# Attention on one core: waits listed in another order, and each group of probability totals issued directly behind a product group

### What is the reference?

```python
B, n, N_HEADS, hd = 2, 2048, 16, 32
scores = jnp.einsum('bqhd,bkhd->bhqk', qh, kh) / np.float32(np.sqrt(hd))
bias = rel_table[_rel_bucket(n)]          # differs from a constant only near the diagonal
scores = scores + jnp.transpose(bias, (2, 0, 1))[None]
attn = jax.nn.softmax(scores, axis=-1)
ctxv = jnp.einsum('bhqk,bkhd->bqhd', attn, vh).reshape(Bb, n, hid)
```

### Which lines change?

On TensorE the total of four steps is issued at step 4f+7, right behind the product of the same step, where it was issued at step 4f+6 by itself; the last one of a pair moves from step 2 to step 3 of the next pair. ScalarE empties the bank of totals one step later. On all engines waits that come true early are put ahead of the one that comes true last, and the exponential of a tile with a band waits only for the band's add. The number and size of all matmuls, adds and copies is the same.

```diff
--- before.py
+++ after.py
@@ -1117,9 +1117,9 @@
 
             def product(n, u, d):
                 qc, kd = d // QD, d % QD
-                pe.wait_ge(exp_done, n * (2 * STEP) + (4 * d + 4 + E0) + START)
                 if kd == 0:
                     pe.wait_ge(av_taken, n * NQC + qc + START)
+                pe.wait_ge(exp_done, n * (2 * STEP) + (4 * d + 4 + E0) + START)
                 for i in range(4):
                     t, a = 2 * d + i // 2, i % 2
                     mm = pe.matmul(av[HD * i:HD * i + HD, :], v[:, u, t % QB, HD * a:HD * a + HD],
@@ -1128,9 +1128,9 @@
 
             def total(n, f):
                 qc, kf = f // QQ, f % QQ
-                pe.wait_ge(added, n * DUOS + (2 * f + 2 + A0) + START)
                 if kf == 0:
                     pe.wait_ge(sum_taken, n * NQC + qc + START)
+                pe.wait_ge(added, n * DUOS + (2 * f + 2 + A0) + START)
                 for i in range(4):
                     mm = pe.matmul(sums[HD * i:HD * i + HD, :], ones[:, :], pp[:, (2 * f + i // 2) % ADDED, i % 2, :],
                                    start=kf == 0, stop=kf == QQ - 1)
@@ -1147,12 +1147,12 @@
                             unit(*units[a])
                     if t == 1 and begun:
                         product(n - 1, (u - 1) % SETS, DUOS - 1)
-                    if t == 2 and begun:
-                        total(n - 1, QUADS - 1)
                     if t % 2 == 1 and t >= 3:
                         product(n, u, (t - 3) // 2)
-                    if t % 4 == 2 and t >= 6:
-                        total(n, (t - 6) // 4)
+                    if t == 3 and begun:
+                        total(n - 1, QUADS - 1)
+                    if t % 4 == 3 and t >= 7:
+                        total(n, (t - 7) // 4)
 
             pe.sem_inc(sum_mm, Q0)
             pe.sem_inc(av_mm, A0)
@@ -1173,34 +1173,35 @@
         @block.scalar
         def _(act):
             def take_products(n, qc):
+                act.wait_ge(cx_out[qc % 2], n * (32 * (NQC // 2)) + 32 * (qc // 2) + START)
                 act.wait_ge(av_mm, n * DUOS + ((qc + 1) * QD + A0) + START)
-                act.wait_ge(cx_out[qc % 2], n * (32 * (NQC // 2)) + 32 * (qc // 2) + START)
                 act.activation(cx[:, qc % 2, :], av, ACT.Copy).then_inc(av_taken, 1)
 
             def take_sums(n, qc):
+                act.wait_ge(sx_out[qc % 2], n * (64 * (NQC // 2)) + 64 * (qc // 2) + START)
                 act.wait_ge(sum_mm, n * QUADS + ((qc + 1) * QQ + Q0) + START)
-                act.wait_ge(sx_out[qc % 2], n * (64 * (NQC // 2)) + 64 * (qc // 2) + START)
                 act.activation(sx[:, qc % 2, :], sums, ACT.Copy).then_inc(sum_taken, 1)
 
             def pair(n, u):
                 for t in range(STEP):
                     for a in range(2):
-                        act.wait_ge(st_mm, n * (2 * STEP) + (2 * t + a + 1) + START)
-                        if segment(t):
-                            act.wait_ge(band_added, n * n_adds + (ADDS[t] + a + 1) + START)
                         if a == 0 and t % 2 == 0:
                             act.wait_ge(av_mm, n * DUOS + ((t - RING) // 2 + 1 + A0) + START)
                             act.wait_ge(added, n * DUOS + ((t - RING) // 2 + 1 + A0) + START)
+                        if segment(t):
+                            act.wait_ge(band_added, n * n_adds + (ADDS[t] + a + 1) + START)
+                        else:
+                            act.wait_ge(st_mm, n * (2 * STEP) + (2 * t + a + 1) + START)
                         act.activation(pe_ring[:, t % RING, a, :], st(u, t, a), ACT.Exp).then_inc(exp_done, 1)
                     begun = not isinstance(n, int) or n > 0
                     if t == 2 and begun:
                         take_products(n - 1, NQC - 1)
-                    if t == 3 and begun:
+                    if t == 4 and begun:
                         take_sums(n - 1, NQC - 1)
                     if t in TAKE_AT:
                         take_products(n, TAKE_AT[t])
-                    if t - 1 in TAKE_AT:
-                        take_sums(n, TAKE_AT[t - 1])
+                    if t - 2 in TAKE_AT:
+                        take_sums(n, TAKE_AT[t - 2])
 
             act.sem_inc(exp_done, E0)
             pair(0, 0)
@@ -1219,15 +1220,16 @@
                 out = mx[:, QB * a + qt, kc:kc + 1]
                 if e == 0:
                     dve.wait_ge(nm_done, n + START)
-                dve.wait_ge(unit_mm, n * UNITS + (e + 1) + START)
                 if 4 * kc <= qt + 1 and 4 * kc + 3 >= qt - 1:
                     at = PAD + kc * CH - (qt - 1) * P
                     dve.wait_ge(unit_max, n * UNITS + (e - 1 + U0) + START)
+                    dve.wait_ge(unit_mm, n * UNITS + (e + 1) + START)
                     dve.sem_inc(held, 1)
                     dve.tensor_tensor_reduce(out=trash[:, e % 2, :], in0=s1(u, e), in1=wide[:, u, a, at:at + CH],
                                              scale=1.0, scalar=-3.0e38, op0=ALU.add, op1=ALU.max,
                                              accum_out=out).then_inc(unit_max, 1)
                 else:
+                    dve.wait_ge(unit_mm, n * UNITS + (e + 1) + START)
                     dve.tensor_reduce(out, s1(u, e), AX.X, ALU.max).then_inc(unit_max, 1)
 
             def maxima(n):
@@ -1287,9 +1289,9 @@
         def _(pool):
             def pair(n):
                 for d in range(DUOS):
-                    pool.wait_ge(exp_done, n * (2 * STEP) + (4 * d + 4 + E0) + START)
                     if d % 2 == 0:
                         pool.wait_ge(sum_mm, n * QUADS + ((d - ADDED) // 2 + 1 + Q0) + START)
+                    pool.wait_ge(exp_done, n * (2 * STEP) + (4 * d + 4 + E0) + START)
                     pool.tensor_tensor(pp[:, d % ADDED, :, :], pe_ring[:, 2 * d % RING, :, :],
                                        pe_ring[:, (2 * d + 1) % RING, :, :], ALU.add).then_inc(added, 1)
```

### What did one profiled run look like?

The page is one execution under the profiler, slowest core; times in us unless marked ns, Lnnn a source line. Parts: engine busy times, 40 slices in busy tenths (PEclk is TensorE's granted clock), DMA queues, the critical chain, the costliest instruction groups (busy, mean ns, idle before and its releaser), DMA issues. The chain is left out here.

```text
span 4118.9 us, 62117 instructions
## 1 busy us (share of the span) xinstructions
PE 3733.3 (91%) x17724; PEld 2220.5 (54%) x17724; DVE 2366.2 (57%) x4632; ACT 1540.5 (37%) x2628; POOL 1978.2 (48%) x977
## 2 busy tenths in 40 slices
PE   6889999499699999999999999999996659999998
PEld 3677777377444444444434444444432448888887
DVE  3344534344498787777777777778851852222222
ACT  2111111122016565555656555656665111111111
POOL 1343443343216666565656666666665543333333
PEclk8899999799769999999999999999998889999999
DMA  6432231445620222211222212222001951000000
GB/s 228 130 113 70 70 108 46 147 169 196 181 61 12 58 58 61 58 39 28 60 58 58 61 23 45 60 58 58 12 9 58 317 179 42 31 31 31 31 31 31
DMA packets 178959, 320.84 MB, mean 78 GB/s; under 512 B 53795, under 2 KB 70339, under 8 KB 168775
## 3 DMA queue, kind: packets, MB, share of 16 engines
q1 hardware_dynamic: 170437, 311.39, 26.3%
q10 hardware_dynamic: 8256, 6.29, 0.6%
HBM read 219.44 MB, written 103.95 MB: 79 GB/s over the span
## 5 line engine op out<-in xcount | busy, mean ns | idle before, releaser
L1293 POOL TENSOR_TENSOR probs<-probs 128x1024 f32<-128x1024 f32 x512 | 1221.0, 2385 | 868.2 <-ACT probs L1194 868.2
L1194 ACT ACTIVATE probs<-ps 128x512 f32<-128x512 f32 x2048 | 1127.0, 598 | 768.6 <-PE ps L1115 473.2
L1231 DVE TENSOR_REDUCE mx<-ps 128x1 f32<-128x512 f32 x1344 | 886.4, 685 | 183.2 <-PE ps L1109 183.2
L1115 PE MATMUL ps<-q,k 128*128 128x512 f32 x2048 | 898.4, 444 | 39.1 <-ACT probs L1194 29.9
L1109 PE MATMUL ps<-k,q 126*128 126x512 f32 x2048 | 847.3, 427 | 52.2 <-DMA v<-v_d 32.0
L1115 PEld LDWEIGHTS ps<-q,k 128*128 128x128 f32 x2048 | 382.2, 188 | 811.3 <-ACT probs L1194 688.1
L1227 DVE CUSTOM_DVE_ANT_0 trash<-ps,wide 128x512 f32<-128x512 f32 x704 | 475.1, 687 | 157.5 <-PE ps L1109 130.1
L1125 PE MATMUL ps<-probs,v 128*32 128x512 f32 x4096 | 548.9, 608 | 7.3 <-ACT cx L1178 6.8
L1109 PEld LDWEIGHTS ps<-k,q 126*128 126x128 f32 x2048 | 403.8, 197 | 150.4 <-DVE mx L1227 47.6
L1801 POOL TENSOR_TENSOR u_lo<-u,u_hi 128x512 fp32r<-128x512 f32 x128 | 176.0, 1377 | 447.9 <-DVE u_hi L1751 447.9
L1252 DVE TENSOR_TENSOR ps<-ps,wt 128x256 f32<-128x256 f32 (+2 forms) x704 | 306.4, 439 | 138.3 <-PE ps L1115 136.8
(11 more groups left out here) (213 smaller groups left out, 4817.8 us busy)
## 6 DMA issues: line engine op xcount, KB each, us to landing
rb<-ratio_d SPq DMA_DIRECT2D x128, 128.0 KB, 4.4
q<-q_hi_d SPq DMA_DIRECT2D x32, 512.0 KB, 8.2
k<-k_hi_d SPq DMA_DIRECT2D x32, 512.0 KB, 10.7
ctx_t_d<-cx SPq DMA_DIRECT2D x128, 128.0 KB, 2.3
x<-x_d SPq DMA_DIRECT2D x16, 1024.0 KB, 5.6
xk<-in_x_t SPq DMA_DIRECT2D x8, 1024.0 KB, 11.4
xt<-in_x_chunks SPq DMA_DIRECT2D x8, 1024.0 KB, 7.9
y<-in_x_tiles SPq DMA_DIRECT2D x8, 1024.0 KB, 5.5
```

Source lines behind the costliest of these rows:

```text
L1115: pe.matmul(st(u, t, a), k[:, u, a, kt * P:(kt + 1) * P], q[:, u, a, qc * CH:(qc + 1) * CH], start=True, stop=True).then_inc(st_mm, 1)
L1194: act.activation(pe_ring[:, t % RING, a, :], st(u, t, a), ACT.Exp).then_inc(exp_done, 1)
L1231: dve.tensor_reduce(out, s1(u, e), AX.X, ALU.max).then_inc(unit_max, 1)
L1293: pool.tensor_tensor(pp[:, d % ADDED, :, :], pe_ring[:, 2 * d % RING, :, :], pe_ring[:, (2 * d + 1) % RING, :, :], ALU.add).then_inc(added, 1)
```

### What were the times without the change?

| | |
|---|---|
| time, median of 3 (range) | 4120.7 us (4117.5 to 4122.4) |
| profiled execution: its own time, span | 4120.69 us, 4118.9 us |
| attention, about | 1330 us to 3170 us of the span |
| busy in 2200:2300 us (attention): PE, DVE, ACT, POOL | 98.05, 79.52, 61.90, 63.15 us |
| TensorE clock granted in that stretch | 1.00 |
| busy in the whole span: PE, DVE, ACT, POOL | 91%, 57%, 37%, 48% |

### What did the forecast say?

It took TensorE as the limit in steps without a band and VectorE in band steps. From 4120.7 us, 43 - 12 + 5 = 36 us off gave 4085 us, range 4055 to 4112.

### Faster or slower?

Faster: a run takes 0.94% less time than it did.

| | before | after |
|---|---|---|
| time, median (range), 6 runs each | 4119.1 us (4112.8 to 4125.0) | 4080.3 us (4075.6 to 4086.8) |
| profiled execution: span | 4118.9 us | 4076.4 us |
| last exponential of the attention starts at | 3161.5 us | 3120.2 us |

The ratio is 0.9906, with a 95% interval of 0.9894 to 0.9918: 39 us faster. Of the 42.5 us between the two spans 41.4 lie ahead of the last exponential, and 37.8 of those between its first and its last exponential (1955.0 us before, 1917.2 us after), so the attention is where the time went.

A forecast was written before the change was run, and what follows sets the result against it.

The forecast's parts named there:

- The glued total: Attention steps without a band: a total right behind a product costs TensorE 0.91 us instead of 1.18, 158 x 0.27 = 43 us gained.
- a record's overhang: TensorE timeline: a matmul's record of about 0.40 us runs some 0.16 us past its issue step, used to estimate 0.91 us.
- In band steps it should vanish: The 22 band steps of a pair's 64: VectorE's adds and maxima set the pace, so TensorE's 0.27 us saving counts nothing.
- The borders: Quarter ends: the total no longer runs before the product's wait for ScalarE; 0.4 us at 30 band-free borders, 12 us lost.
- The waits: Reordered waits shorten ScalarE's start at every fourth exponential; mostly hidden, 5 us gained.

### Why was the prediction right in its sum and wrong in its terms?

**The main cause.** The kernel became 39 us faster (4119.1 to 4080.3 us) by two things that help each other. A group of totals that directly follows a product group costs TensorE 0.86 us in place of 1.19, and the reordered waits take 0.19 us off the start of ScalarE's first exponential of every even step with a band. The totals alone, with the old waits, gave 13 us (4106.5), the waits alone 12 us (4107.1). (A total issued directly behind a product is called glued here.) Pulling total and product apart by one `unit` matmul, a score tile of a later pair of heads, with everything else as changed, gave back 52 us (4132.2).

**The glued total: mechanism right, size a little under, place wrong.** I said that a group of totals pays an entry and an exit, that gluing saves about 0.27 us of it, and that only the 42 steps of 64 without a band feel it: 43 us. The saving is 0.33 us by the medians of the starts: before, 0.321 us into the group, 0.996 out of it and 0.104 more at the matmul behind the next, less the 0.235 of a plain follower, 1.19 us; after, 0.882 plus 0.972 less 0.996, 0.86 us. I mis-sized it by taking a record's overhang for the cost of the switch.

With the new waits and the border cost taken out (total issued ahead of the product, 4055.4 us, against the waits alone, 4107.1 us) moving and gluing the totals is worth 52 us, and 158 totals at 0.33 are 52 too. But that agreement is partly luck, for the 52 us are made up otherwise. Moving the total to its later step without gluing it (one unit matmul in between) costs 25 us (4107.1 to 4132.2 us); gluing it there, total first, saves 77 us (4132.2 to 4055.4 us), in all sixteen blocks of four steps that a pair of heads has (timed by the starts of the exponentials), 0.26 to 0.52 us in each, with or without a band. "In band steps it should vanish" was wrong: between the waits alone and the glued pair with the total first, the blocks of steps 20 to 23 and 40 to 43 became 0.32 us longer each and the two of steps 56 to 63 together 0.79 us shorter. And the last pair of heads, which makes no units and which I left at nothing, lost: from its first exponential to its last it took 97.5 us before and 105.1 us after.

The Trainium skill, page TensorEngine Tiling (Array Packing), section Key Properties, says that a change of the tiling mode drains TensorE, while a change of tile within a mode need not; the spacings agree (total to product 0.88 us, but 1.43 us with a single full-width matmul of 0.24 between them), and the page gives no price for it.

**The borders: mechanism right, the dear one left out.** I said that at a quarter's end the total no longer covers ScalarE's copy of the product bank, and put 12 us on it, 0.4 us at each of the two band-free borders of a pair. Turning the glued pair round, so that the total runs during the copy, gained 25 us (4080.3 to 4055.4 us). All four borders pay, 1.00, 0.18, 0.17 and 0.20 us in order; the last two are the band-free ones, at under half of my price, and the first of a pair pays most. That one and the second I had left out: they lie in band steps, where I took VectorE for the limit and TensorE's time for free. But at the first TensorE idled 0.92 us and then did the total, and VectorE, the supposed limit, stood empty for 1.20 us. Being the limit of a stretch did not shield VectorE from a gap that outlasted the few tiles queued for it (the rings have three banks).

**The waits: the failed step.** I wrote "mostly hidden, 5 us", with no row for it. They gave 12 us with the totals in their old place and 26 us on top of the moved totals (4106.5 to 4080.3 us). Of these 26, the waits of ScalarE's exponential alone gave 17 (4087.8 us with the totals moved) and those of VectorE's maxima about 7 (4102.2 us, less surely). In band steps the exponential is, by the program, a link of a closed loop: score, VectorE's add, exponential, bank free, next score. Before the change its two waits on the ring (products done, sums done) were written behind the one that comes true last: 0.229 us from the add to the exponential, 0.035 us with them ahead. The Trainium skill, page Perfetto Trace Analysis, section Identifying Dependency Chains, notes that an instruction that waits on several engines may get semaphore instructions ahead of it with the further conditions; that agrees with the 0.229 us of the exponential with more waits beside 0.034 us of the one without. ScalarE is busy for 37% of the span, and that is slack of throughput, not of latency. How the 0.19 us reach the time is argued from the loop and not isolated: with the waits alone the blocks of steps 20 to 23 and 40 to 43 kept their length (7.86 and 7.86, 7.80 and 7.87 us), and the gain of up to 0.18 us a block lies mostly behind them and at the pair's ends.

**Why the two parts together give 14 us more than alone** is shown only in part. Moving the totals lengthened the blocks of band steps 20 to 23 and 40 to 43 by 0.49 and 0.48 us with the old waits, but by 0.32 us each with the new ones. With the totals moved, the exponential's waits alone took the first of them from 8.35 to 8.18 us, and VectorE's alone left it at 8.35. The exponential's waits also took 0.17 us off each of the three later blocks that hold a quarter's border, VectorE's at most 0.10. So a late exponential, which cost these band blocks nothing before, costs them where a double group stands. A double group keeps TensorE away from the scores for about 2.2 us in place of 1.3, and the loop may have to fill its three banks anew after it; that reading fits, but no run isolates it.

**The sum.** By the runs, added in this order: waits 12, moving and gluing 52 (-25 for the later place, 77 for adjacency), product ahead of the total at the borders -25, together 39 us. Predicted: 5, 43 and -12, together 36. The errors cancelled; the forecast time was better than the reasoning, and that much of it was luck.

### What carries over to other kernels?

Put TensorE groups of the same narrow shape behind each other where TensorE sets the pace, and look at the stretches where another engine does: two groups at once cost 0.32 us a block in band steps here. When the first of them waits for a bank to be emptied, put there the one that has no such wait: that order was worth a further 25 us. Write the wait that comes true last as the last one, above all on an engine that is little busy but stands in a loop with few buffers; price it by the delay from its releaser to its start and not by the engine's busy share. And where one pace-setting engine is said to hide a delay, compare the delay with the work that is queued for it.

### What did the runs show of the hardware?

A score matmul behind a group of four 32-column matmuls starts 0.996 us after the group did, and the next full-width matmul 0.338 us after that instead of 0.235; a second such group behind the first starts after 0.88 us, and the score matmul 0.972 us after that. Entering a group costs 0.32 instead of 0.235 us. All this is at a granted clock of 0.99 to 1.00 (the stretch from 2200 to 2300 us of the kernels before and after), the level of 2.4 GHz. Two waits on the ring that stand behind the one that comes true last cost ScalarE's exponential 0.19 us (0.229 against 0.035 us behind the add, medians of 176 places).
